# A recurrent block and a mixture of experts on one core: five edits to the order of the work and 16 spare matrix products

## The chip, the cores and the metric

The kernel runs on one core of a Trainium2 chip. The metric is the device time of one execution in microseconds (us); lower is better. The kernel before takes 567.56 us, the median of three runs (567.38 to 568.19). The engines are TensorE (PE, its weight loads PEld), VectorE (DVE), ScalarE (ACT), GpSimd (POOL) and SyncE (SP), which here only sends transfers.

## The reference, cut to what matters

The input x is 2 x 2048 tokens of 128 channels, in fp32, so 4096 tokens. After a layer norm two branches are computed and joined.

```python
xn = layernorm(x)
# s: recurrent block, 16 heads of 8 keys by 8 values
h = rms_norm(xn, ln1);  xx = shift(h) - h            # "difference"
r, k, v = (h + xx*mu_r) @ Wr, (h + xx*mu_k) @ Wk, (h + xx*mu_v) @ Wv
g = silu((h + xx*mu_g) @ Wg)                          # "gate"
decay = exp(-exp(w0 + tanh((h + xx*mu_w) @ wA) @ wB))
# over time, for each head: o = r (S + u k v);  S = decay S + k v
o = group_norm(o) * g
x1 = xn + o @ Wo
s = x1 + gelu(rms_norm(x1, ln2) @ w1) @ w2            # 128 -> 512 -> 128
# g2: 16 experts, each takes its 512 best tokens, plus a shared expert
scores = sigmoid(xn @ gate_w.T);  ids = top_k(scores.T, 512)
eo = (silu(xin @ gw + gb) * (xin @ up_w + up_b)) @ down_w + down_b   # xin = xn[ids]
moe = zeros.at[ids].add(eo * score) + shared(xn)
out = x + s * silu(moe)
```

## The kernel before, in words

The 4096 tokens are cut into 8 segments of 512 (NSEG), channels or heads on the 128 partitions. Each expert works on 512 gathered tokens as well, so nearly every instruction works on a 128 x 512 tile in fp32. A product with 512 columns shows in the profile as two instructions (x2).

**Before the passes** the kernel normalises, finds each expert's 512 tokens by a bitwise search (30 steps), and does segments 0 and 1 of the recurrent branch up to a point, and the shared expert, between the steps of the search. Then TensorE builds the lists of tokens (`list_quarter`, `spread_list`, L1323), VectorE writes the indices (`idx_out`, L737), GpSimd gathers the rows of expert 0 by four indirect transfers (`gather`, L448), and TensorE turns them (`turn_x`, L1334). Between its gathers for experts 0 and 1 GpSimd makes products of key and value for segment 1 (`kv`, L436); the difference xx of segment 3 (`diff`, L428) follows behind all of these.

**The passes.** The rest is a loop written out by hand on every engine: passes p = 1 to 8, each of 8 steps i = 0 to 7. Pass p handles two experts, e0 = 2(p-1) and e0 + 1, four steps each (f = 0 to 3: one quarter of the 512 hidden units a step), beside the scan of segment p, the projections of segment p + 1 and the normalisation and feed-forward of segment p - 1. No engine looks ahead: each runs its own list in order and waits on semaphores.

- *TensorE.* `expert_step` (L1343, L1344) makes the gate and up product of a step; it waits until the weights are loaded (`w_loaded`) and until the hidden product two steps earlier has been made. `expert_down` (L1353) is the down product of the expert before, at steps 0 and 4: 32 instructions into bank pY. Beside them, by step: 0: the value projection (`proj`, L1170) and `center_o` (L1188); 1: `ff2` of two segments back (L1238) and `var` (L1204); 2: key and r projections; 3: `w_out` (L1211); 4: `add_o` half 0 (L1196), and the first decay product; 5: `lora_out` (L1177) and the gate projection; 6: `own` (L1183), which waits until ScalarE has taken the gate out of the bank that both use, and `turn_h2` (L1219), which waits for the first exponential of the decay, as it writes the bank that the decay product leaves; 7: `ff1` (L1230), four products of 512 columns into two banks in turn, so that the third waits for the first gelu; then `add_o` half 1.
- *ScalarE.* `silu_step` (L1041) in each step, and the functions between products. At step 5 it does `rms` (L1009), `decay` (two exponentials, L996 and L998) and then `gate_next` (a silu, L960); at step 6 silu, then `h2_out`; at step 7 four gelus (L1018). Exp, silu, Ln and gelu need different tables, so a change of function costs an instruction ACT_TABLE_LOAD; Copy and Tanh need none here.
- *VectorE.* In each step a `scan` (L557, the recurrence for one of 8 values), `column` (L566: r times state) and `hid_step` (L746, the hidden product of the step before); besides `sum_o` (L594), `mixes` (L549, the five inputs of projections, for segment p + 2), `normalise` (L612, L615) at step 3, `residual` (L620, L624), `kv` (L582) from step 4 on, `own` (L607) at step 7 and `scale_y` (L753).
- *GpSimd.* `diff` of segment p + 2, gathers for two experts ahead, and `scatter` (L457), four indirect transfers that add an expert's rows to the sum in memory. A scatter waits for the landing of the expert's before it.
- *SP.* In each pass: `spread_v` (L362, L365: the values of segment p + 1 go to memory, and come back spread over the partitions, 2 MB), then `load_expert(e0 + 1)` (L354: gate and up weights, 512 KB; L356: down weights, 256 KB), a reload of x (L372) and `load_expert(e0 + 2)`. The weights of an expert lie in one of two buffers, all three signal on `w_loaded`, and a load waits for the down product of the expert two before it (`y_made`), gate and up weights too.

**Pass 8** has no scan. At steps 6 and 7 TensorE does `ff1` and `ff2` of the last segment, and behind them the down product of expert 15. VectorE scales it in one instruction, GpSimd scatters it, SP loads the sum back (L414), and ScalarE and VectorE join the branches.

## Time and profile before

| what | value |
|---|---|
| median of three runs | 567.56 us |
| the profiled execution | 568.85 us |
| its span, first to last instruction | 567.0 us |
| mean granted TensorE clock | 0.931 of full |
| TensorE busy | 450.0 us (79%), 2106 instructions |
| VectorE busy | 400.8 us (71%) |
| ScalarE busy | 256.9 us (45%) |
| GpSimd busy | 280.2 us (49%) |
| TensorE's share of the chain of waits | 59% |

The span is timed from the first to the last instruction of one execution; the execution's own time has some 1.8 us more. The chain of waits is followed back from the last instruction, at each step to what released it. A granted clock of 1.0 is 2.4 GHz, 0.5 is 1.2 GHz; a mean between them is a stretch with both. "issue" as the releaser of a wait means that no engine's instruction released it as far as the profile shows.

### The profile page before, as it was taken

Reading aid. Unit: us, or ns where it says so; the run is one execution under the profiler, and the core shown is the slowest. Engines: PE = TensorE matmul, PEld = TensorE weight load, DVE = VectorE, ACT = ScalarE, POOL = GpSimd, SP = SyncE. Lnnn points to the kernel's source line nnn. Section 1 sums busy time; section 2 is a strip of 40 time slices with the busy share of each in tenths; the row PEclk is TensorE's granted clock in tenths of the full one; section 3 lists DMA queues with packets and bytes.
Section 4 is the critical chain, followed back from the end, with each engine's and each line's share of the span. In section 5 each row is a group of like instructions: output and inputs, shape, how many; then the busy total and the mean of one; then the engine's idle time right before and its main releaser. Section 6 shows DMA issues by size and latency. Waiting matters only on the chain.

```text
span 567.0 us, 6287 instructions
## 1 busy us (share of the span) xinstructions
PE 450.0 (79%) x2106; PEld 263.0 (46%) x2106; DVE 400.8 (71%) x799; ACT 256.9 (45%) x396; POOL 280.2 (49%) x205
## 2 busy tenths in 40 slices
PE   1868778776746889987988998998799899999900
PEld 1443435444532444653753554374365455566600
DVE  7587999988953696596689579659757847725106
ACT  3484443231113465536456455542745555546403
POOL 4960852440029663657277185455717627623340
PEclk9977999998897798998999999899899999999965
DMA  8206760000251831762483193176238304332238
GB/s 224 70 1 151 202 149 0 1 2 19 75 178 50 190 72 25 174 167 36 94 188 79 46 237 83 27 161 176 40 75 206 80 16 105 80 85 33 20 63 251
DMA packets 46784, 55.70 MB, mean 98 GB/s; under 512 B 4832, under 2 KB 39072, under 8 KB 45728
## 3 DMA queue, kind: packets, MB, share of 16 engines
q1 hardware_dynamic: 35488, 46.37, 30.9%
q0 software_dynamic: 11264, 8.92, 10.4%
q8 instruction: 17, 0.28, 0.2%
q14 instruction: 15, 0.12, 0.1%
HBM read 42.43 MB, written 12.85 MB: 97 GB/s over the span
## 4 chain that ended last, share of the span: by engine, by line
PE 59%; ACT 16%; DVE 10%; issue 6%; POOL 5%; DMA 3%; POOLq 0%; SPq 0%; DVEq 0%; ACTq 0%
PE pY L1353 9%; PE pG L1343 8%; PE pU L1344 7%; PE pR L1170 4%; PE pR L1238 4%; PE pO L1196 3%; PE pY L1260 3%; PE pR L1230 2%; PE pG L1249 2%; ACT second L1041 2%; PE pR L1183 2%; PE pU L1250 2%; POOL second L448 2%; ACT L1018 2%; PE pR L1211 2%
## 5 line engine op out<-in xcount | busy, mean ns | idle before, releaser
L457 POOL DMA_INDIRECT moe_sum<-y,idx x64 | 114.9, 1796 | 134.0 <-DVE y L753 119.4
L1041 ACT ACTIVATE second<-pG,ex_bias 128x512 f32<-128x512 f32 x64 | 44.0, 688 | 103.7 <-PE pU L1344 103.6
L557 DVE TENSOR_TENSOR_SCAN state<-dec,state 128x512 f32<-128x512 f32 x64 | 86.3, 1348 | 1.2 <-POOL state L436 1.2
L1343 PE MATMUL pG<-second 128*128 128x512 f32 x128 | 72.5, 650 | 10.8 <-issue 7.0
L746 DVE SCALAR_TENSOR_TENSOR second<-pU,ex_bias,second 128x512 f32<-128x512 f32 x64 | 47.2, 739 | 41.8 <-PE pY L1353 25.9
L1344 PE MATMUL pU<-second 128*128 128x512 f32 x128 | 67.3, 608 | 0.0
L1353 PEld LDWEIGHTS pY<-second 128*128 128x128 f32 x512 | 59.6, 192 | 7.2 <-issue 6.7
L448 POOL DMA_INDIRECT second<-row_table,idx x32 | 38.1, 1190 | 45.1 <-DVE idx L737 36.1
L1353 PE MATMUL pY<-second 128*128 128x128 f32 x512 | 59.8, 275 | 0.0
L566 DVE TENSOR_TENSOR rs<-r,state 128x512 f32<-128x512 f32 x64 | 47.6, 744 | 0.2
L465 POOL TENSOR_TENSOR second<-second 128x512 f32<-128x512 f32 x16 | 20.7, 1298 | 42.3 <-ACT second L1025 42.3
L1343 PEld LDWEIGHTS pG<-second 128*128 128x128 f32 x128 | 22.7, 204 | 40.2 <-issue 32.9
L1344 PEld LDWEIGHTS pU<-second 128*128 128x128 f32 x128 | 25.6, 200 | 33.5 <-issue 33.5
L448 POOL DMA_INDIRECT tmp<-row_table,idx x32 | 35.9, 1121 | 9.3 <-issue 9.3
L1230 PE MATMUL pR<-h2T,w_f 128*128 128x512 f32 x64 | 30.9, 605 | 7.8 <-ACT gl L1018 7.8
L549 DVE SCALAR_TENSOR_TENSOR mix<-xx,vec,hT 128x512 f32<-128x512 f32 x40 | 30.5, 777 | 8.4 <-POOL xx L428 8.4
L1170 PE MATMUL pR<-mix,w_rkvg 128*128 128x512 f32 x64 | 35.8, 660 | 0.0
L1024 ACT ACTIVATE second<-pG 128x512 f32<-128x512 f32 x16 | 9.6, 597 | 48.7 <-PE pY L1260 32.6
L1238 PEld LDWEIGHTS pR<-w_f,gl 128*128 128x128 f32 x256 | 29.8, 192 | 3.8 <-issue 3.8
L582 DVE TENSOR_TENSOR state<-state,k_sb 128x512 f32<-128x512 f32 x48 | 31.1, 689 | 0.1
L1238 PE MATMUL pR<-w_f,gl 128*128 128x128 f32 x256 | 29.9, 275 | 0.0
L594 DVE TENSOR_TENSOR cv<-pO,cv 128x512 f32<-128x512 f32 x8 | 5.5, 689 | 34.3 <-PE pO L1196 34.3
(168 smaller groups left out, 799.1 us busy)
## 6 DMA issues: line engine op xcount, KB each, us to landing
state<-v_dram SPq DMA_DIRECT2D x8, 2048.0 KB, 12.6
second<-in_ex_gu SPq DMA_DIRECT2D x16, 512.0 KB, 3.2
second<-in_ex_dn SPq DMA_DIRECT2D x16, 256.0 KB, 3.5
row_table<-xa SPq DMA_DIRECT2D x8, 288.0 KB, 8.5
state<-in_x SPq DMA_DIRECT2D x4, 512.0 KB, 5.7
v_dram<-v_sb SPq DMA_DIRECT2D x8, 256.0 KB
moe_sum<-y SPq DMA_DIRECT2D x8, 256.0 KB, 2.3
xa<-in_x SPq DMA_DIRECT2D x8, 256.0 KB, 14.4
```

What stands on the lines that cost most here:

```text
L448: G.indirect_dma_start(xg[e % EP][:, q, :], None, rows[:, :], bass.IndirectOffsetOnAxis(ap=idx[:, e * NB + q:e * NB + q + 1], axis=0)).the ...
L457: G.indirect_dma_start(moe_sum[:, :], bass.IndirectOffsetOnAxis(ap=idx[:, e * NB + q:e * NB + q + 1], axis=0), y[:, e % 2, q, :], None, co ...
L557: V.tensor_tensor_scan(kvS[:, i, 1:SEG + 1], dec[c % 2], kvS[:, i, 1:SEG + 1], kvS[:, i, 0:1], ALU.mult, ALU.add).then_inc(scan_done, 1)
L566: V.tensor_tensor(rs[:, i % NRS, :], r_sb[c % 2], kvS[:, i, 0:SEG], ALU.mult).then_inc(rs_ready, 1)
L746: V.scalar_tensor_tensor(hid[:, f, :], pU[f % 2][:, :], ex_bias[:, 1, e * NF + f:e * NF + f + 1], sg[:, f % 2, :], ALU.add, ALU.mult).then ...
L1041: A.activation(sg[:, f % 2, :], pG[f % 2][:, :], ACT.Silu, bias=ex_bias[:, 0, e * NF + f:e * NF + f + 1]).then_inc(sg_ready, 1)
L1170: X.matmul(o[0:LORA, :] if name == "A" else o[:, :], w, mix[:, m, :], start=True, stop=True).then_inc(made[name], 1)
L1230: X.matmul(pR[F_BANK[f]][:, :], w_f1[:, f * P:(f + 1) * P], h2T[:, :], start=True, stop=True).then_inc(made["F"], 1)
L1238: ins = X.matmul(pR[BANK["FO"]][:, b * P:(b + 1) * P], gl[:, f, b * P:(b + 1) * P], w_f2[:, f, :], start=(f == 0), stop=(f == NF - 1))
L1343: X.matmul(pG[f % 2][:, :], wx[:, e % 2, 0, f * P:(f + 1) * P], rhs, start=True, stop=True)
L1344: X.matmul(pU[f % 2][:, :], wx[:, e % 2, 1, f * P:(f + 1) * P], rhs, start=True, stop=True).then_inc(gu_made, 1)
L1353: ins = X.matmul(pY[:, b * P:(b + 1) * P], hid[:, f, b * P:(b + 1) * P], wx[:, e % 2, 2, f * P:(f + 1) * P], start=(f == 0), stop=(f == NF ...
```

## The change

Five edits.

1. **SP.** A load of an expert is split in gate and up weights (`load_gu`) and down weights (`load_dn`), with semaphores of their own. `load_gu(e)` waits only for the gate and up products of expert e - 2, `load_dn(e)` for the down product of e - 2, as before. In a pass `load_gu(e0 + 1)` stands ahead of `spread_v`.
2. **ScalarE and TensorE, the pass.** `gate_next` stands ahead of `decay`; `h2_out` ahead of the silu of step 6. `ff1` and `gelu` are split in two halves of two products: the first at step 7, the second at step 0 of the next pass. `center_o` stands ahead of the value projection, `own` ahead of `turn_h2`, as before. On VectorE `own`, `scan` and `column` of step 7 stand ahead of its hidden product.
3. **GpSimd.** The difference of segment 3 is made between the fourth and fifth product for segment 1 (kv(1,3) and kv(1,4)), ahead of the gather of expert 1.
4. **TensorE at the first gather.** `keep_busy(16)`: 16 products of 512 columns whose result nobody reads, into bank pR[0], between `spread_list` and the first `turn_x`.
5. **The last pass.** `ff1` and `ff2` of the last segment stand behind the down product of expert 15. That product is written to two banks (pY, and pO, which is free by then), scaled block by block (`scale_last`), and each of the four blocks is scattered when it is scaled.

```diff
-                def load_expert(e):
...
+                def load_gu(e):
+                    if e >= 2:
+                        after(sp, gu_made, (e - 1) * NF)
+                    sp.dma_start(wx[:, e % 2, 0:2, :], ...).then_inc(gu_loaded[e % 2], 16)
+                def load_dn(e):
                     if e >= 2:
                         after(sp, y_made, e - 1)
+                    sp.dma_start(wx[:, e % 2, 2, :], ...).then_inc(dn_loaded[e % 2], 16)
@@ SP, pass p
+                    if p >= 2:
+                        load_gu(e0 + 1)
                     if p + 1 < NSEG:
                         spread_v(p + 1)
                     if p >= 2:
-                        load_expert(e0 + 1)
+                        load_dn(e0 + 1)
                         reload_x(p - 2)
                     if e0 + 2 < E:
-                        load_expert(e0 + 2)
+                        load_gu(e0 + 2)
+                        load_dn(e0 + 2)
@@ GpSimd
                 def scatter(e, *blocks):
-                    after(pool, y_ready, e + 1)
+                    if e < E - 1:
+                        after(pool, y_ready, e + 1)
                     after(pool, dram_written, e * 16 * NB)
                     for q in blocks:
+                        if e == E - 1:
+                            pool.wait_ge(last_ready, q + 1)
...
                 kv(1, 3)
+                diff(3)
                 kv(1, 4)
                 gather(1, 0, 1, 2, 3)
...
-                    if p + 2 < NSEG:
+                    if 1 < p < NSEG - 2:
                         diff(p + 2)
@@ VectorE
+                def scale_last():
+                    e = E - 1
+                    after(v, dram_written, e * 16 * NB - 16 * NB)
+                    for b in range(NB):
+                        v.wait_ge(last_made, b // 2 + 1)
+                        half = pY if b < NB // 2 else pO
+                        V.tensor_scalar(y[:, e % 2, b, :], half[:, b * P:(b + 1) * P], xg[e % EP][:, b, e + D:e + D + 1],
+                                        None, ALU.mult).then_inc(last_ready, 1)
...
+                        if i == 7 and c < NSEG:
+                            own(c)
                         if not ahead:
                             scan(p, i)
+                        if i == 7:
+                            column(p, i)
...
-                        if i == 7 and c < NSEG:
-                            own(c)
                         if n == 0:
                             column(p, NRS - 1)
-                        elif i != 1 and not ahead:
+                        elif i not in (1, 7) and not ahead:
...
                 hid_step(*prev(NSTEP))
+                scale_last()
                 block_out(last)
-                scale_y(E - 1)
@@ ScalarE
+                        if i == 0 and p >= 2:
+                            gelu(p - 2, 1)
+                        if i == 6 and not tail:
+                            h2_out(p - 1)
                         if n:
                             silu_step(e, f)
...
                             if i == 5:
+                                gate_next(c)
                                 decay(c)
-                                gate_next(c)
-                        if i == (5 if tail else 6):
+                        if i == 5 and tail:
                             h2_out(p - 1)
-                        if i == (6 if tail else 7):
-                            gelu(p - 1)
+                        if i == 7:
+                            gelu(p - 1, 0)
+                            if tail:
+                                gelu(p - 1, 1)
@@ TensorE
+                def keep_busy(n):
+                    pe.wait_ge(dec_made, 3)
+                    for _ in range(n):
+                        X.matmul(pR[0][:, :], ident[:, :], xnT[:, 0, :], start=True, stop=True)
...
                     for b in range(NB):
+                        half = pO if e == E - 1 and b >= NB // 2 else pY
...
+                        if e == E - 1 and b % 2:
+                            ins.then_inc(last_made, 1)
...
                 spread_list()
+                keep_busy(16)
                 pe.wait_ge(pY_taken, 2 * NSEG)
                 turn_x(0)
...
                         if i == 0:
+                            if p >= 2:
+                                ff1(fin - 1, 1)
+                            center_o(fin)
                             if going:
                                 proj("V", MIX_V, c, ...)
-                            center_o(fin)
...
                         if i == 7:
+                            ff1(fin, 0, ...)
                             add_o(p, 1)
@@ TensorE, the last pass, written out (last = NSEG - 1)
+                    expert_step(e, f)
+                    if i == 0:
+                        ff1(last - 1, 1)
+                        center_o(last)
+                    if f == 0:
+                        expert_down(e - 1)
+                    if i == 1:
+                        ff2(last - 1)
+                        var(last, (taken["F"], last * NF))
+                    if i == 2:
+                        turn_x(e + 1)
+                    if i == 3:
+                        w_out(last, (taken["VAR"], last + 1))
+                    if i == 5:
+                        turn_h2(last, (taken["FO"], last))
+                pe.wait_ge(taken["O"], NSEG)
                 expert_down(E - 1)
+                ff1(last, 0, (taken["WO"], NSEG))
+                ff1(last, 1)
+                ff2(last)
```

## Rows read from the trace of the kernel before

**Rows 1.** Windows: two passes (columns: us; busy and instructions by engine; clock; DMA share; GB/s).

```profile
244.64:293.05 48.41, 43.47 (x191) 24.48 (x191) 36.42 (x65) 25.35 (x36) 27.52 (x19) 0.96 0.49 112
293.05:339.10 46.05, 41.77 (x191) 23.69 (x191) 35.68 (x64) 25.35 (x36) 26.11 (x19) 1.00 0.49 114
```

**Rows 2.** Waits grouped: engine, line, releaser; total us, times, longest.

```profile
PE pR L1183 <- ACT g L960: 13.7, 7, 2.3
...
DVE mix L549 <- POOL xx L428: 8.4, 1, 8.4
...
PE pR L1230 <- ACT gl L1018: 7.8, 8, 1.0
...
PE pG L1343 <- issue: 7.0, 5, 1.9
```

**Rows 3.** Chain of waits: down products at step 4, passes 1, 3, 4, 6, 7, 8.

```profile
198.41 3.57 PE pY L1353 x32
...
295.00 3.57 PE pY L1353 x32
...
341.05 3.57 PE pY L1353 x32
...
437.66 3.57 PE pY L1353 x32
...
482.86 3.57 PE pY L1353 x32
...
518.24 3.58 PE pY L1353 x32
```

**Rows 4.** Timeline of SP's queue, pass 3.

```profile
324.57 0.55 SPq L365 DMA_DIRECT2D state<-v_dram  x1
325.17 0.58 SPq L354 DMA_DIRECT2D second<-in_ex_gu  x1
```

**Rows 5.** Lines L365 and L354 by source: time to landing.

```profile
DMA to landing us min/median/max: 11.9/12.6/13.3
...
DMA to landing us min/median/max: 3.1/3.2/3.9
```

**Rows 6.** Chain of waits inside passes: start us, us, what.

```profile
329.44 0.86 PE pR L1204 x2
...
338.15 0.95 issue
...
450.66 1.76 PE pR L1183 x2
```

**Rows 7.** Timeline of ScalarE, step 5 of pass 2.

```profile
303.40 1.28 ACT L996 ACT_TABLE_LOAD   x1
304.69 0.69 ACT L996 ACTIVATE dec<-pR,vec 128x512 f32<-128x512 f32 x1
...
307.35 0.60 ACT L960 ACTIVATE g<-pR 128x512 f32<-128x512 f32 x1
```

**Rows 8.** Timeline of VectorE, passes 2 and 3.

```profile
292.97 0.73 DVE L746 SCALAR_TENSOR_TENSOR second<-pU,ex_bias,second 128x512 f32<-128x512 f32 x1
...
309.83 0.68 DVE L566 TENSOR_TENSOR rs<-r,state 128x512 f32<-128x512 f32 x1
...
339.69 0.72 DVE L746 SCALAR_TENSOR_TENSOR second<-pU,ex_bias,second 128x512 f32<-128x512 f32 x1
```

**Rows 9.** Timeline of TensorE at the first gather.

```profile
164.05 0.42 PE L1323 MATMUL pU<-second,ident 128*32 128x16 f32 x16
173.34 1.09 PE L1334 MATMUL pY<-ident,second 128*128 128x128 f32 x4 [8.86 <-DMA second<-row_table,idx]
```

**Rows 10.** Chain of waits near the end.

```profile
529.16 3.25 DMA moe_sum<-y,idx
```

**Rows 11.** Timeline of GpSimd near the end.

```profile
540.22 1.55 POOL L457 DMA_INDIRECT moe_sum<-y,idx  x1 [9.52 <-DVE y L753]
```

**Rows 12.** Window from the end of the list on, columns as in rows 1.

```profile
164.00:168.00 4.00, 0.47 (x32) 0.37 (x25) 3.82 (x10) 0.00 (x0) 2.45 (x2) 0.96 0.97 315
```

63 lines of the change are left out of this document (33 added, 30 removed).

## The prediction

> **What bounds the kernel now.** I read the windows by pass first. From one down product at step 4 of a pass to the next, TensorE is busy 41.77 us of 46.05 in the third pass, and VectorE 35.68 [rows 1]: the stretch is bound by TensorE and by what TensorE waits for. In the second pass it is 43.47 of 48.41 for the same 191 instructions, at a mean granted clock of 0.96 instead of 1.00: part of its work ran at the lower level. The grouped waits [rows 2] name TensorE's waits: 13.7 us in 7 times for ScalarE's gate ahead of L1183, 7.8 in 8 for the first gelu ahead of L1230, 7.0 in 5 ahead of L1343 for something with no releaser on an engine. VectorE once waits 8.4 us for GpSimd's difference. The chain of waits [rows 3] runs through TensorE for seven passes, with a down product in each, and ends with two scatters of the last experts. So a microsecond taken from a TensorE wait in a pass counts in full, until VectorE's own chain is reached.
>
> **The change, part by part.**
>
> *Weights first.* SP sends the 2 MB spread of the values at 324.57 and only then asks for the gate and up weights of the pass's second expert, at 325.17 [rows 4]. The weights alone land in 3.2 us, the spread in 11.9 to 13.3 [rows 5]; TensorE begins step 4 only after 0.95 us with no work, at 339.10 [rows 6], which fits weights queued behind the spread. That is the 7.0 us of [rows 2], over five passes. Now this load goes ahead of the spread and waits only for the up product of two experts earlier, at the end of the pass before. The wait goes. SP's next items, the spread and the down weights, are not held up by it: their own signals come later. The spread itself starts later in the pass, since the value product now stands behind two feed-forward products and the centring: three products of 0.86 (L1204 is one such [rows 6]), 2.6 us, and 0.5 for the gelu's table on ScalarE, 3.1 in all. Its reader on VectorE comes about as far into the pass as before, because the same two products stand ahead of it too: by the schedule below spread and reader are 17.0 us apart, against 13.3 at most for landing. I cost this at nothing, with 3.7 us of cover; beyond it, each microsecond is paid six times.
>
> *Gate ahead of the decay.* ScalarE now does rms until 303.4, a table load of 1.28, two exponentials, another load and then the gate, from 307.35 to 307.95; TensorE's L1183 waits for it [rows 7]. TensorE had then waited 2.25, so it came to L1183 at 305.7. With the gate first there is no load before it: it ends at 304.1. The transposes behind it wait for the first exponential, done at 306.1, when TensorE arrives at about 306.6. The six waits of 2.25 in the passes go, 13.5 of the 13.7 us. What is late next is ScalarE's silu of step 6: it stands behind the decay, the h2 copy and the load, and ends at about 40.0 us of the pass, counted from its step 0; VectorE asks for it at 41.3 (rms to silu by the durations of [rows 7]).
> Here a rule can be weighed. The row shows the load at 303.40 lasting 1.28 and the exponential starting at 304.69, nothing beside it [rows 7]. The Trainium skill (ScalarE: Activation LUTs, What ACT_TABLE_LOAD costs) adds a drain of some 1.38 us to each load. Two loads stand ahead of that silu, so by the page it would be 1.5 us late in five passes, and the kernel would take about 531. The trace has the duration for the same thing, 1.29 from start to start; by that the page's drain does not show here, and I give it no chance of its own.
>
> *First feed-forward product halved.* The third product waited 0.97 for the first gelu, eight times, 7.8 us [rows 2]. Now the pass's last step does two products, and the other two follow step 0 of the next, 3 us later: by then two gelus are done. In the last pass all four products stand behind the last expert, off the path (below). All of the 7.8 goes.
>
> *VectorE's order at step 7* (own, scan, column ahead of the hidden product) costs nothing in work. It serves the halves, whose second product wants the bank that own frees.
>
> *What the pass becomes.* The third pass was at full clock: 46.05 - 2.25 - 0.97 - 0.95 = 41.9 for TensorE. The others end there too, if their lost clock (43.47 against 41.77 busy) came from the 2.25 us wait: after such a wait L1183 took 1.76 [rows 6] against 0.86 for one such product. VectorE: from the variance product at 329.44 to the end of the hidden product of step 3 at 339.69 + 0.65 is 10.9 us [rows 6, 8]; TensorE's work over the same stretch, 329.44 to 341.05 without the 0.95, is 10.7. So 0.3 us of wait appears before the down product. From 292.97 + 0.65 to the last column's end, 309.83 + 0.65, VectorE works 16.9 us without a gap [rows 8]; TensorE's work there is 41.9 less the first half, 16.9 too. The two engines come out level: a period of 42.2.
> Down products stood at 198.41 and 437.66, five periods, 239.25 us [rows 3]. Now four of 42.2 and one of 41.9 (no third mix product any more) are 210.7: **28.5 us** gained. 437.66 to 482.86 loses waits of 2.25 and 0.97 and some 1.3 of half clock ([rows 6]: 0.9 in one product, the rest in the next): **4.5**. 482.86 to 518.24 loses 0.97: **1.0**.
>
> *Ahead of the passes.* TensorE ends the list at 164.5 and waits 8.9 us for the first gather, until 173.34, where it resumes at the lower clock: 1.09 us for four transposes, some 0.45 at full clock [rows 9]. The 16 spare products take 16 x 0.86 = 13.8 us, to 178.2, so they overrun the wait by 4.9. From there at full clock: transposes 0.4, centring and value product 1.7, steps 0 and 1 3.4, to 183.8. The difference is ready, so VectorE's 8.4 us wait is gone and the chain is ScalarE's: silu 0.7, three loads, Ln, Exp, silu, two copies, to 191.5; output product 1.2, add 1.0, step 4 1.9, to 195.6, and the hidden product of step 3 at about 196.1. The old down product stood at 198.41: **2.3** gained. Without the spare products the same chain, starting at 173.34 at half clock, comes out 2.7 us sooner: the difference brings the gain, the spare products give about half of it back. GpSimd pays 1.0 us before the second gather, whose rows are wanted only at 186.
>
> *The end.* The scatter of expert 14 lands at 529.16 + 3.25 = 532.4 [rows 10], and that of 15 begins at 540.22 [rows 11], because its product stood behind the whole last feed-forward. Counted from the down product at 518.24: three steps and transposes to 527.4, silu and hidden 528.9, half of the down product 530.7, one scaled block at 531.0. That is before 532.4, so expert 15's scatter begins behind 14's landing, at 532.7: **7.5** gained, and then waits for nothing more. The feed-forward behind it ends near 541, while the last scatter lands at 541.5: covered.
>
> *Sum.* 28.5 + 4.5 + 1.0 + 2.3 + 7.5 = 43.8. The profiled execution took 568.85 (span 567.0), the median 567.56: 525.0 for such an execution, **523.8** for the median.
>
> **The rivals.**
> A. *VectorE binds the pass.* It has no slack in the second half of a pass and 0.3 less than none in the first; each wait that I missed there is paid five times. If each pass takes 43.7 instead of 42.2, the time is 523.8 + 7.5 = 531.3. For it: the two engines come out level. Against: VectorE idles 10 us of the 46 [rows 1], most of it behind TensorE, which gives it back.
> B. *The spare products run at half clock.* The clock stood at 0.96 in the window that opens with the end of the list [rows 12], though the engine idled in it, but what comes before are small products. All of them at half would end at 192.0, 13.8 later: 537.6; a third of them 528.4. The Trainium skill (TensorE: Matmul & The Clock Gate, What's actually happening) has the gate open under activity; by it this stays small.
> C. *A wait is not what it seems.* If step 4 waits for something else than its weights, 7 us stay, less the 0.3 x 5: 529.3.
> D. *Slower: the clock falls under load.* With no idle left in seven passes, TensorE's granted clock might fall instead of hold. Its work there is some 290 us at full clock; each microsecond of work at the lower level costs one more. 43.8 us of it (15%) at the lower level bring the kernel to 567.6, a quarter of it to 596. Against: the third pass held 1.00 while 91% busy [rows 1], and the clock falls in rows only behind waits.
>
> **How the numbers follow.** The forecast has 0.65, A 0.18, B 0.06, C 0.06, D 0.03; 0.02 for gains better than summed beyond the range. The unknown costs reach 4 us below (the spare products' 2.7, 1.3 of waits that vanish) and the range's upper end takes in A and C with some 3 us more: 518.5 to 534.5. About 0.2% (1.1 us) is what a measurement of this kernel can tell from no change. Faster 0.96, same 0.01, slower 0.03.
>
> **What would show it.** Right: no ScalarE wait before the own product (L1183's twin), no gelu wait before the third feed-forward product, down products at step 4 some 42.2 us apart with a clock of 1.00, the first near 196, 16 products of 0.86 between 164.5 and 178.2, expert 15's first scatter directly behind the landing of 14's last. Wrong: a VectorE wait for the spread, periods over 43, products of 1.7 us in the passes, or a span over 534.

## The result, and the profile after

The changed kernel takes **528.95 us** (528.19 to 529.99, four runs) against 567.47 us (567.35 to 568.19) for the kernel before on the same chip: a ratio of 0.932, with an interval of 0.930 to 0.934. Its profiled execution took 529.99 us, with a span of 528.2. The forecast was 523.8, in a range of 518.5 to 534.5.

The grouped waits of the changed kernel (engine, line, releaser; total us, times, longest):

```profile
PE pO L1229 <- DVE rs L580: 2.9, 4, 1.1
PE pY L1394 <- DVE second L760: 2.0, 5, 0.4
```

Nothing answers to the three TensorE waits of [rows 2] any more: no wait for the gate ahead of the own product (now L1216), none for the first gelu ahead of the third product of `ff1` (now L1263), none without a releaser ahead of step 4 (now L1382). In their place are small waits for VectorE. The one ahead of the down product, 0.4 us five times, was forecast at 0.3. The one ahead of `add_o`, 2.9 us in four times, was not forecast.

Windows of passes 1, 3 and 5, from one down product at step 4 to the next (columns as in [rows 1]):

```profile
194.79:240.73 45.94, 43.04 (x190) 23.70 (x190) 37.63 (x64) 25.18 (x37) 26.64 (x18) 1.00 0.57 125
284.82:328.26 43.44, 42.51 (x191) 23.76 (x191) 37.39 (x64) 25.14 (x37) 26.69 (x19) 1.00 0.56 127
371.70:413.42 41.72, 41.62 (x191) 23.95 (x192) 35.15 (x62) 24.78 (x36) 24.84 (x18) 1.00 0.54 122
```

Against [rows 1] the third pass fell from 46.05 to 43.44 us, and the fifth, the first without a difference on GpSimd, to 41.72, with TensorE busy for all but 0.10 us of it. The clock is at 1.00 in all three. VectorE is busy 1.7 us longer than before in the third pass (37.39 against 35.68), with the same 64 instructions. The two windows are not cut at the same instructions of VectorE, so not all of that is comparable; but 1.1 us of it is one instruction, a scan of 2.40 instead of 1.28, shown below. It is where the forecast fell short.

The chain of waits, to be read against [rows 3] (start us, us, what):

```profile
254.76 3.01 DVE state L571
...
298.87 2.34 DVE state L571
...
342.32 2.33 DVE state L571
...
453.33 3.57 PE pY L1394 x32
498.40 3.19 DMA moe_sum<-y,idx
```

Before, every piece of the chain over 2 us in passes 2 and 3 was TensorE's; now VectorE's `scan` at step 7 is such a piece in each of passes 2 to 4 (and in pass 1, with 2.34 us). The last two passes and the scatters behind them carry the chain as they did.

I set the two profiles side by side from three landmarks: the end of the list of tokens (the last row of `spread_list`), the down products at step 4, and the end. The end of the list lies between 162.5 and 166.2 us in the executions profiled here, behind code that no edit touches, so a count from the end of the list is finer than the span. The second column of "after" is another execution of the same kernel, the last run of the study.

| stretch | before, us | gained, forecast | gained, after | gained, after again |
|---|---|---|---|---|
| end of list to the first down product | 34.19 | 2.3 | 2.1 | 2.1 |
| pass 1 to pass 6 (five periods) | 239.26 | 28.5 | 20.6 | 23.0 |
| pass 6 to 7 | 45.19 | 4.5 | 5.4 | 5.4 |
| pass 7 to 8 | 35.39 | 1.0 | 1.2 | 1.2 |
| last such down product to the end | 48.92 | 7.5 | 8.0 | 8.4 |
| sum | 402.95 | 43.8 | 37.5 | 40.2 |

The five periods after are 45.94, 44.09, 43.44, 43.44 and 41.72 us (starts of TensorE's down product in its timeline; forecast four of 42.2 and one of 41.9). All that is missing is missing there.

### The profile page after: what moved, and what is told of

Its sections match the earlier page's. It is cut to its first block, busy times and chain, and to the rows that moved or that the text cites. A ratio compares the mean times of both kernels' runs of the same rounds, so it can differ in the third digit from the quotient of the medians.

```text
span 528.2 us, 6377 instructions
## 1 busy us (share of the span) xinstructions
PE 451.6 (86%) x2138; PEld 263.1 (50%) x2138; DVE 410.3 (78%) x802; ACT 255.4 (48%) x396; POOL 279.5 (53%) x205
## 4 chain that ended last, share of the span: by engine, by line
PE 53%; DVE 24%; DMA 9%; ACT 6%; issue 5%; POOL 2%; POOLq 0%; DVEq 0%; SPq 0%; ACTq 0%
PE pY L1394 7%; PE pG L1382 5%; PE pU L1383 5%; DMA state<-v_dram 5%; PE pR L1271 5%; DVE state L571 5%; PE pR L1203 4%; PE pR L1263 3%; PE pR L1366 3%; DVE rs L580 3%; DVE mix L563 2%; PE pY L1293 2%; PE pO L1229 2%; DVE state L596 2%; PE pG L1282 2%
## 5 line engine op out<-in xcount | busy, mean ns | idle before, releaser
L571 DVE TENSOR_TENSOR_SCAN state<-dec,state 128x512 f32<-128x512 f32 x64 | 93.0, 1453 | 1.2 <-POOL state L446 1.2
L1382 PE MATMUL pG<-second 128*128 128x512 f32 x128 | 67.8, 611 | 2.0 <-DVE second L760 1.9
L1383 PE MATMUL pU<-second 128*128 128x512 f32 x128 | 65.4, 592 | 0.0
L1394 PEld LDWEIGHTS pY<-second 128*128 128x128 f32 x496 | 57.4, 192 | 13.3 <-issue 7.2
L1394 PE MATMUL pY<-second 128*128 128x128 f32 x496 | 58.6, 276 | 3.6 <-DVE second L760 2.0
L458 POOL DMA_INDIRECT second<-row_table,idx x32 | 37.9, 1184 | 43.7 <-DVE idx L751 34.6
L1383 PEld LDWEIGHTS pU<-second 128*128 128x128 f32 x128 | 24.3, 190 | 30.6 <-issue 30.6
L563 DVE SCALAR_TENSOR_TENSOR mix<-xx,vec,hT 128x512 f32<-128x512 f32 x40 | 34.0, 864 | 3.9 <-PE pR L1203 3.5
L1382 PEld LDWEIGHTS pG<-second 128*128 128x128 f32 x128 | 21.0, 190 | 30.8 <-issue 27.1
L1203 PE MATMUL pR<-mix,w_rkvg 128*128 128x512 f32 x64 | 34.4, 637 | 0.0
L1263 PE MATMUL pR<-h2T,w_f 128*128 128x512 f32 x64 | 30.3, 595 | 0.5 <-DVE cv L621 0.5
L1045 ACT ACTIVATE gl<-pR 128x512 f32<-128x512 f32 x32 | 18.3, 596 | 25.1 <-PE pR L1263 25.1
```

Source lines behind the costliest of these rows:

```text
L458: G.indirect_dma_start(xg[e % EP][:, q, :], None, rows[:, :], bass.IndirectOffsetOnAxis(ap=idx[:, e * NB + q:e * NB + q + 1], axis=0)).the ...
L563: V.scalar_tensor_tensor(mix[:, m, :], xx, vec[:, MUS[m]:MUS[m] + 1], hT[:, c, 1:SEG + 1], ALU.mult, ALU.add).then_inc(mix_ready, 1)
L571: V.tensor_tensor_scan(kvS[:, i, 1:SEG + 1], dec[c % 2], kvS[:, i, 1:SEG + 1], kvS[:, i, 0:1], ALU.mult, ALU.add).then_inc(scan_done, 1)
L1203: X.matmul(o[0:LORA, :] if name == "A" else o[:, :], w, mix[:, m, :], start=True, stop=True).then_inc(made[name], 1)
L1263: X.matmul(pR[F_BANK[f]][:, :], w_f1[:, f * P:(f + 1) * P], h2T[:, :], start=True, stop=True).then_inc(made["F"], 1)
L1382: X.matmul(pG[f % 2][:, :], wx[:, e % 2, 0, f * P:(f + 1) * P], rhs, start=True, stop=True)
```

## Experiments

**My theory**, once the result was in: the four waits that were named are gone, and each was worth what the traces show; what is missing is a new hold-up of VectorE by GpSimd at step 7. **Rivals**: that a wait was worth less than its length (another would take its place, so that undoing an edit costs little); that the step 4 wait was not for the weights; that the order of VectorE at step 7, not GpSimd, makes the scan late; and for the stretch at the gather, that the hoisted difference gains and the spare products pay it back, as forecast, or the reverse. Each edit below is against the changed kernel. "From the end of the list" is span less the end of the list: 365.48 us in the changed kernel's first profile, 362.74 in its second. Where I give what an edit costs or gains from there, it is against the 362.74, and it is what one execution showed. Beside it stands the difference of the medians, against 528.95 us.

### Undoing one edit at a time

**u_gate**: the decay ahead of the gate again.

```diff
                             if i == 5:
-                                gate_next(c)
                                 decay(c)
+                                gate_next(c)
```

> The changed kernel (528.95 us) with the decay ahead of the gate again on ScalarE. If TensorE's own time sets every pass, the wait of 2.25 us before the own product comes back six times and with it some 1.3 us of half clock each time: 546 to 550 us. If VectorE sets the passes in which GpSimd's difference runs, most of the 2.25 us is hidden there, since TensorE waits for VectorE's last column anyway: 537 to 543 us. If the gate was no part of the gain: 529.

Measured: 539.77 us, ratio to before 0.949 (0.943 to 0.955); 10.8 us more in the median, 11.9 from the end of the list. TensorE's timeline in a pass, and windows of two passes with the difference:

```profile
344.33 1.12 PE L1216 MATMUL pR<-ruk,headones 128*128 128x512 f32 x2 [2.25 <-ACT g L986]
```

The windows:

```profile
284.86:331.06 46.20, 43.44 (x191) 24.27 (x191) 36.51 (x64) 25.16 (x37) 26.70 (x19) 0.96 0.53 118
331.06:375.56 44.50, 41.74 (x191) 23.69 (x191) 36.58 (x64) 25.12 (x37) 26.69 (x19) 1.00 0.52 123
```

The wait of 2.25 is back to the hundredth. In one of these two passes it takes the clock with it (0.96, and 1.7 us more of busy time for the same 191 instructions), as in the second pass of [rows 1]. Six waits of 2.25 and that loss come to more than 11.9. Where GpSimd's difference runs, part of the wait only takes the place of what the changed kernel loses to VectorE (in the pass at 331.06 VectorE is busy 36.58 us, 0.8 less than in the changed kernel, and the pass is 1.06 us longer, not 2.25).

**u_halves**: all four products of `ff1` at step 7 again.

```diff
-                            if p >= 2:
-                                ff1(fin - 1, 1)
...
                             ff1(fin, 0, (taken["C"], c + 1) if going else (taken["WO"], p))
+                            ff1(fin, 1)
                             add_o(p, 1)
```

(and so in the last pass, with ScalarE's gelus at their old places.)

> The changed kernel with all four first feed-forward products and gelus at step 7 again. If the wait for the first gelu is 0.97 us as it was before: 7 times 0.97, 535.7 us. If the new order on ScalarE has made that gelu later (its silu of step 6 now stands behind the decay, and the gelu's table behind that), the wait is 2.4 us a pass and only partly hidden behind the wait for the last column: 537 to 541 us. If VectorE alone sets the passes: 529 to 530.

Measured: 541.49 us, ratio 0.952 (0.947 to 0.958); 12.5 us more in the median, 15.2 from the end of the list in the profiled execution, which took 543.19. The grouped waits:

```profile
PE pR L1260 <- ACT gl L1045: 14.9, 7, 2.4
```

The wait for the first gelu is not the 0.97 of [rows 2] but 2.4. With the gate first, ScalarE's silu of step 6 stands behind two table loads, as the forecast had worked out, and the gelus stand behind that silu; without the halves TensorE pays for it. The two edits depend on each other: gate-first alone would have moved a good part of its wait from step 6 to step 7.

**u_load**: the gate and up weights behind the spread again.

```diff
                     e0 = 2 * (p - 1)
-                    if p >= 2:
-                        load_gu(e0 + 1)
...
                     if p >= 2:
+                        load_gu(e0 + 1)
                         load_dn(e0 + 1)
```

> The changed kernel with the gate and up weights of a pass's second expert behind the spread of the values again. If they queue behind the 2 MB, TensorE waits at step 4 until some 15 us after the spread is sent, about 3 us in each of five passes: 541 to 547 us. If the wait at step 4 was for something else (the prediction's rival C), nothing changes: 529.

Measured: 533.88 us (533.40 to 539.77, five runs), ratio 0.940 (0.935 to 0.946); 4.9 us more in the median. The profiled execution is the slowest of the five, 539.77 where the others took 533.4 to 534.8, and has 9.2 us more from the end of the list. Its grouped waits:

```profile
PE pG L1381 <- issue: 9.9, 5, 3.6
```

The waits at step 4 without a releaser on an engine come back, five of them, 1.2 to 3.6 us long. So they are waits for weights queued behind the 2 MB spread, and the rival for step 4 falls. The size is less sure. The median lies between the two forecasts (541 to 547, and 529). In the profiled execution the waits come to more than the 7.0 of [rows 2], and the granted clock is 0.97 or 0.98 in three of the five periods, where it is 1.00 in the changed kernel; no trace of one of the four faster executions was kept. So the edit is worth some 5 us here, and up to 9 in one execution.

**u_tail**: the last segment's feed-forward ahead of the down product of expert 15 again.

```diff
                 pe.wait_ge(taken["O"], NSEG)
-                expert_down(E - 1)
                 ff1(last, 0, (taken["WO"], NSEG))
                 ff1(last, 1)
                 ff2(last)
+                expert_down(E - 1)
```

(and on VectorE `scale_last` behind `block_out(last)`, so that its list follows the same order.)

> The changed kernel with the last segment's feed-forward ahead of the down product of expert 15 again (the scaling and scatter by block kept). If the order at the end was worth the 7.5 to 8 us: 535.5 to 537 us. If most of it came from scattering by block: 530 to 532.

Measured: 537.41 us, ratio 0.944 (0.938 to 0.949), 8.5 us more in the median and 7.5 from the end of the list. From the last down product at step 4 to the end it takes 47.54 us, against 40.88 in the changed kernel and 48.92 before: the order is worth 6.7 us there. The other 1.4 is left for the scaling and scatter by blocks, which this kernel keeps, and for whatever else differs in the stretch; it was not tested alone.

By the medians the four undoings cost 10.8 + 12.5 + 4.9 + 8.5 = 36.7 us, beside the 38.5 that the whole change gains. By the profiled executions it is 11.9 + 15.2 + 9.2 + 7.5 = 43.8 beside 40.2, but the second and third of these four are from executions that ran 1.7 and 5.9 us over their medians. So the sum is about the whole, and which side of it is not shown. None of the four was worth nothing, and the gate and the halves are not independent.

### The start: spare products and difference

TensorE's and VectorE's timelines of the changed kernel at the first gather:

```profile
163.07 14.00 PE L1366 MATMUL pR<-xnT,ident 128*128 128x512 f32 x32
176.91 0.60 PE L1373 MATMUL pY<-ident,second 128*128 128x128 f32 x4
```

VectorE's:

```profile
179.33 4.42 DVE L563 SCALAR_TENSOR_TENSOR mix<-xx,vec,hT 128x512 f32<-128x512 f32 x1 [3.49 <-PE pR L1203]
```

The 32 instructions of the spare products take 14.0 us, with a granted clock of 1.00 over the window 163.07 to 176.90: the full level from the start. The transposes behind them take 0.60 instead of the 1.09 of [rows 9]. On VectorE the 8.4 us wait for the difference is gone, but the instruction that stood behind it takes 4.42 us instead of 0.75. It stands beside three products of GpSimd, 179.48 to 183.19.

**u_spare**: without `keep_busy(16)`.

```diff
                 spread_list()
-                keep_busy(16)
                 pe.wait_ge(pY_taken, 2 * NSEG)
```

> The changed kernel without the 16 spare products. If they only overran the wait for the gather, as predicted: 2.7 us less, 526.2. If VectorE's wait for the spread in the first pass absorbs what is gained before it: 0.5 to 1.2 less, about 528. If they pay for themselves by the clock: 529 to 532, with a half clock until about 188 us.

Measured: 528.42 us, ratio 0.930 (0.925 to 0.935). TensorE's timeline:

```profile
166.17 0.42 PE L1356 MATMUL pU<-second,ident 128*32 128x16 f32 x16
175.40 1.08 PE L1373 MATMUL pY<-ident,second 128*128 128x128 f32 x4 [8.82 <-DMA second<-row_table,idx]
176.28 1.91 PE L1221 MATMUL pO<-cv,center 128*128 128x512 f32 x2
177.99 1.91 PE L1203 MATMUL pR<-mix,w_rkvg 128*128 128x512 f32 x2
179.70 1.17 PE L1382 MATMUL pG<-second 128*128 128x512 f32 x2
```

After the idle 8.82 us TensorE runs at the lower level for 4.3 us (granted clock 0.50 from 175.40 to 179.70, 1.91 a product) and is back at the full one (0.99 to 195.57) on its own. The first down product, at 195.57, comes 29.40 us after the end of the list, against 32.07 with the spare products: they cost 2.67 there, the forecast's 2.7. But from the end of the list to the end only 0.9 is gained, and in the median nothing that can be told: in this profile VectorE then waits 1.95 us for the first spread, which comes no sooner. The spare products are a loss of 2.7 us at the gather, and in these two profiles the wait takes most of it back.

**u_diff3**: the difference of segment 3 behind the gather again, the spare products kept.

```diff
                 kv(1, 3)
-                diff(3)
                 kv(1, 4)
...
-                    if 1 < p < NSEG - 2:
+                    if p + 2 < NSEG:
                         diff(p + 2)
```

> The changed kernel with the difference of segment 3 back behind all products for segment 1. The prediction saw VectorE's 8.4 us wait vanish; by that it would come back and step 2 would start 1 us after 184.5, with the kernel at 530 to 532. By the changed kernel's trace the mix behind the difference ended at 183.75 anyway, as it took 4.42 us beside the products, so the hoist bought under 1.5 us: 529 to 530.2.

Measured: 530.13 us, ratio 0.934 (0.927 to 0.940), as the changed kernel. VectorE's timeline:

```profile
183.48 0.75 DVE L562 SCALAR_TENSOR_TENSOR mix<-xx,vec,hT 128x512 f32<-128x512 f32 x1 [8.39 <-POOL xx L438]
```

The wait of 8.39 is back and the mix ends at 184.23; in the changed kernel it ends at 179.33 + 4.42 = 183.75. The first down product comes 32.07 us after the end of the list in both. So while the spare products are there the hoist is worth nothing. With neither (the kernel before) it is 34.19, with the spare products alone 32.07, with the hoist alone 29.40, and with both 32.07. If the other edits count for nothing ahead of the first down product (the kernel before lacks them too, so this is not shown), the hoist would have gained 4.8 us by itself, and the spare products keep all but the 2.1 that they gain without it.

**x_kv**: the five products of key and value ahead of GpSimd's second gather instead of around it.

```diff
                 kv(1, 4)
-                gather(1, 0, 1, 2, 3)
                 kv(1, 5)
...
                 kv(1, 7)
+                gather(1, 0, 1, 2, 3)
```

> The changed kernel with GpSimd's last three products for segment 1 ahead of the gather of expert 1. If the mix of 4.42 us at 179 us is long because it stands beside these three products, it goes back to 0.75 and TensorE's wait of 0.95 us at step 2 goes; the spread of the values still lands at about 199 us and holds VectorE there, so the gain is 0 to 0.5 us: 528.5 to 529. If the spread waits for these products and not for the values' store, it starts and lands earlier too: 526 to 527.5. If the later gather is missed by TensorE at step 2: 529.5 or more.

Measured: 529.65 us, ratio 0.930 (0.925 to 0.936): no difference. VectorE's timeline, then GpSimd's:

```profile
172.40 6.93 DVE L571 TENSOR_TENSOR_SCAN state<-dec,state 128x512 f32<-128x512 f32 x1 [1.18 <-POOL state L446]
```

GpSimd's:

```profile
172.31 1.05 POOL L438 TENSOR_TENSOR xx<-hT 128x512 f32<-128x512 f32 x1
173.31 4.94 POOL L446 TENSOR_TENSOR state<-state,k_sb 128x512 f32<-128x512 f32 x4
```

The mix is back at 0.75 (at 180.17), and the first down product still comes 32.08 us after the end of the list. The victim is now the scan: 1.28 alone, 3.27 in the changed kernel at the same place, 6.93 here. It starts 0.09 us after GpSimd's difference and ends at 179.33, 1.08 us after the last of GpSimd's products (178.25): about a scan's length. GpSimd's products keep their time (1.24 each). One side is held and the other isn't slowed, so this is no shared bandwidth.

### The passes: VectorE and GpSimd at step 7

VectorE, GpSimd and TensorE in the changed kernel at the end of pass 3's steps (start us, us):

```profile
340.97 0.75 DVE L563 SCALAR_TENSOR_TENSOR mix<-xx,vec,hT 128x512 f32<-128x512 f32 x1
341.63 0.69 DVE L621 TENSOR_TENSOR cv<-pR,v_sb 128x512 f32<-128x512 f32 x1
342.24 2.40 DVE L571 TENSOR_TENSOR_SCAN state<-dec,state 128x512 f32<-128x512 f32 x1
344.67 0.69 DVE L580 TENSOR_TENSOR rs<-r,state 128x512 f32<-128x512 f32 x1
```

GpSimd's:

```profile
341.94 1.61 POOL L438 TENSOR_TENSOR xx<-hT 128x512 f32<-128x512 f32 x1
```

TensorE's:

```profile
343.94 1.06 PE L1229 MATMUL pO<-rs,selv 128*32 128x512 f32 x6
345.42 1.05 PE L1229 MATMUL pO<-rs,selv 128*32 128x512 f32 x2 [0.42 <-DVE rs L580]
346.40 1.12 PE L1382 MATMUL pG<-second 128*128 128x512 f32 x2
```

GpSimd's difference needs VectorE's last mix, done at 341.72, and begins at 341.94, ahead of the scan at 342.24. The scan takes 2.40 instead of 1.28, and the column that needs it comes 1.1 us late. TensorE loses more than its 0.42 of wait. The eight instructions of `add_o` (four parts of 32 columns of the array) are through in 1.00 us when all is ready (338.61 to 339.61 in x_mix2, below) and take 2.46 here (343.94 to 346.40); I take it that the last part then runs behind the others and not beside them. Before, the scan stood directly behind that mix. In passes 1, 3 and 4 it began 0.3 us ahead of the difference and took 1.28 (pass 4 of the kernel before, VectorE, then GpSimd):

```profile
353.84 1.28 DVE L557 TENSOR_TENSOR_SCAN state<-dec,state 128x512 f32<-128x512 f32 x1
```

GpSimd's:

```profile
354.14 1.82 POOL L428 TENSOR_TENSOR xx<-hT 128x512 f32<-128x512 f32 x1
```

In its pass 2 the scan was 0.96 ahead and nearly through. In pass 2 of the changed kernel, though, the records have the scan first, and it is held longest:

```profile
254.68 3.08 DVE L571 TENSOR_TENSOR_SCAN state<-dec,state 128x512 f32<-128x512 f32 x1
```

GpSimd's:

```profile
255.04 1.62 POOL L438 TENSOR_TENSOR xx<-hT 128x512 f32<-128x512 f32 x1
```

What stays the same is the end. The scan ends 2.70 to 2.72 us after the start of the difference in passes 1 to 4 here, whether it starts 0.36 us ahead of it or 0.30 behind; in u_gate, where it starts 0.73 or 1.37 behind, it takes 1.98 or 1.33 and ends at the same point. So it is the difference that sets when the scan is done. Pass 2 is 44.09 us long where passes 3 and 4 are 43.44, and its scan takes 0.67 more: the period follows the scan. Which of two records that start within 0.4 us of each other goes first is more than GpSimd's records can tell.

**x_mix**: the last mix directly ahead of the scan, at step 7.

```diff
                             own(c)
+                            if p + 2 < NSEG:
+                                mixes(p + 2, MIX_G)
...
-                            mixes(p + 2, *{3: (MIX_R, MIX_K), 5: (MIX_W,), 6: (MIX_G,)}.get(i, ()))
+                            mixes(p + 2, *{3: (MIX_R, MIX_K), 5: (MIX_W,)}.get(i, ()))
```

> The changed kernel with one thing moved on VectorE: the last mix product of the segment two ahead stands directly before the scan of step 7 (behind own) instead of ahead of own. GpSimd's difference waits for this mix, so the scan now starts before the difference instead of after it. If the scan of 2.4 to 3.1 us beside the difference is what costs the passes 1 to 4 their 1.2 us each over the predicted 42.2, the scan goes back to 1.28, TensorE's wait for the last column goes, and the kernel takes 522.5 to 525 us. If VectorE's own work is simply too much for the pass: 528 to 529.

Measured: 527.42 us, ratio 0.926 (0.921 to 0.932), between the two forecasts; passes 2 to 4 take 42.95 us instead of 43.44. VectorE's timeline, then GpSimd's:

```profile
340.41 1.28 DVE L571 TENSOR_TENSOR_SCAN state<-dec,state 128x512 f32<-128x512 f32 x1
341.72 1.35 DVE L580 TENSOR_TENSOR rs<-r,state 128x512 f32<-128x512 f32 x1
```

GpSimd's:

```profile
340.58 1.94 POOL L438 TENSOR_TENSOR xx<-hT 128x512 f32<-128x512 f32 x1
```

Now the scan is first by 0.17 us and takes its 1.28. The difference is stretched to 1.94, and the column behind the scan, which reads two tiles of SBUF too, is held to 1.35 instead of 0.69. The hold-up goes where the order sends it.

**x_mix2**: the last mix behind the hidden product of step 7, so that scan and column are done when the difference begins.

```diff
                             hid_step(*prev(n))
+                        if i == 7 and p + 2 < NSEG:
+                            mixes(p + 2, MIX_G)
```

(and out of step 6, as in x_mix.)

> The changed kernel with the last mix product of the segment two ahead on VectorE behind the hidden product of step 7, so that GpSimd's difference stands beside neither the scan nor the last column. With the mix ahead of the scan (x_mix) the difference was slowed instead and then stood beside the column (1.35 us instead of 0.69), and a pass still took 42.95. If the meeting of the two engines is all that is missing to the predicted 42.2: down products 42.0 to 42.3 us apart, 523 to 525 us. If VectorE's amount of work is what binds: 42.9 as in x_mix, 526.5 to 528.

Measured: **524.34 us** (523.14 to 525.31), ratio 0.926 (0.924 to 0.928), against 529.55 us and 0.935 (0.932 to 0.937) for the changed kernel in the same series: the best version, by 5.2 us. VectorE's timeline:

```profile
336.24 1.27 DVE L571 TENSOR_TENSOR_SCAN state<-dec,state 128x512 f32<-128x512 f32 x1
337.55 0.69 DVE L580 TENSOR_TENSOR rs<-r,state 128x512 f32<-128x512 f32 x1
...
339.68 2.13 DVE L596 TENSOR_TENSOR state<-state,k_sb 128x512 f32<-128x512 f32 x2
```

The window of such a pass, and the grouped waits:

```profile
280.37:322.92 42.55, 41.73 (x190) 23.54 (x190) 36.96 (x64) 25.13 (x37) 26.79 (x19) 1.00 0.56 126
```

The waits:

```profile
PE pY L1396 <- DVE second L760: 2.0, 5, 0.4
PE pO L1223 <- DVE cv L608: 1.6, 4, 0.7
```

The wait ahead of `add_o` has gone, and TensorE is busy 41.73 us, close to the 41.62 of a pass with no difference. The 42.55 are that, 0.40 ahead of the down product, 0.32 ahead of `center_o` in this pass, and 0.1 of gaps. The 0.32 is the last of the hold-up: the two products of `kv` now meet the difference and take 2.13 instead of 1.29, and `sum_o` behind them is late.

**x_weigh**: x_mix2, with `weigh_own` at step 4 instead of 3, to take 0.4 us off VectorE's list ahead of the down product.

```diff
-                        if c < NSEG and i == 3:
+                        if c < NSEG and i == 4:
                             weigh_own(c)
```

> x_mix2 with VectorE's product for the own term (weigh_own) at step 4 behind the residual instead of at step 3. The hidden product that TensorE's down product waits for then comes 0.67 us sooner. If the 0.40 us wait before each down product is the chain that the prediction gave (0.3), it goes in five passes and nothing takes its place: 521.5 to 523. If VectorE's second half of a pass has no room for it: the same as x_mix2, 523 to 525.

Measured: 524.55 us, ratio 0.925 (0.923 to 0.927): as x_mix2, so the forecast of 521.5 to 523 did not come. TensorE's timeline:

```profile
262.21 1.12 PE L1223 MATMUL pO<-cv,center 128*128 128x512 f32 x2 [0.67 <-DVE cv L608]
```

The wait ahead of the down product goes, and the one ahead of `center_o` grows from 0.32 to 0.67. VectorE's list is level with TensorE's over the pass, so moving this piece only moved the wait.

**x_best**: x_weigh and x_kv together, and no spare products.

> x_weigh without the 16 spare products, and with GpSimd's products for segment 1 ahead of the gather of expert 1. From the end of the list to the first down product of step 4 the changed kernel took 32.07 us and u_spare 29.40; with the earlier spread VectorE's wait for it in the first pass goes too: 518 to 521 us. If the spread still lands as late: 520.5 to 522.5.

Measured: 531.54 us, ratio 0.939 (0.936 to 0.941): 7 us worse than x_mix2, and 9 or more over both forecasts. The timelines of GpSimd (last gather of expert 1), SP and TensorE:

```profile
183.27 0.94 POOL L458 DMA_INDIRECT second<-row_table,idx  x1 [0.30 <-issue]
```

SP's:

```profile
182.17 0.55 SPq L372 DMA_DIRECT2D state<-v_dram  x1
```

TensorE's:

```profile
194.17 1.12 PE L1375 MATMUL pY<-ident,second 128*128 128x128 f32 x4 [10.59 <-DMA second<-row_table,idx]
```

Here the gather of expert 1 is still being issued when the 2 MB spread of the values goes out at 182.17. It lands only at 194.17, 10.9 us after that issue began (the median for these gathers is 3.3 us), and TensorE stands for 10.59 us. In x_kv, with its spare products, the same order of GpSimd cost nothing: there the spread goes out at 185.20, behind the last issue, which is over at 184.26. The three edits were not tried in pairs, so which of them brings the collision about is not separated.

**after_again**: the changed kernel once more, beside the last three.

> The changed kernel once more, beside the three others. 528 to 529.5 us. Its profiled execution had 45.94 us between the first two down products of step 4, and 2.44 us of VectorE's wait for the spread; u_tail, whose first pass is the same, had 44.02. If that was one execution's chance: about 44.0 here. If it belongs to the kernel: 45.9 again.

Measured: 529.55 us (528.83 to 529.98), ratio 0.935 (0.932 to 0.937), level with the first series. Its first period is 43.67 us, where the first profile had 45.94. VectorE's timeline in that first profile shows what the difference is:

```profile
199.74 1.29 DVE L596 TENSOR_TENSOR state<-state,k_sb 128x512 f32<-128x512 f32 x2 [2.44 <-DMA state<-v_dram]
```

The spread, sent at 184.06, took until 199.7, 15.6 us, against 13.3 at most in [rows 5]; here this wait is 0.2. In the other runs it lies between 0.3 and 2.0 us (x_best has none). It changes from execution to execution, so 2.3 of the 3.7 us that the first profile's pass 1 had over 42.2 are not in the change. Why the same transfer took 15.6 us in one execution and 13.4 in the other is open.

## Why the prediction was right, point by point

The sign and the range held, and so did the mechanism of each edit but the one at the gather. One term of the sum was too large, and two of the signs that the forecast named for being wrong came true: periods over 43 us, in passes 1 to 4, and a wait of VectorE for the spread, in pass 1 alone. Both belong to the term for the passes.

- *Weights first*: right. The 7.0 us of waits are gone, and undoing the edit costs 4.9 in the median (9.2 in its profiled execution). The spread was costed at nothing, with 3.7 us of cover: in passes 2 to 7 VectorE never waits for it, in pass 1 it does, by 0.2 to 2.4 us. The forecast's schedule was for a pass in its stride, and pass 1 has less cover: a landing of 13.4 us was just too late there, by 0.19.
- *Gate ahead of the decay*: right. The six waits are gone, and the half clock behind them. The silu of step 6 was forecast ahead of VectorE's need by 1.3 us. ScalarE's timeline has it end at 343.30, and VectorE's next hidden product begins at 345.48 with no wait named: 2.2 us ahead, of which the held scan gives 1.1. The table load ahead of the exponential again lasts 1.28 (the drain that the Trainium skill adds, in ScalarE: Activation LUTs, What ACT_TABLE_LOAD costs, does not show): 

```profile
337.22 0.60 ACT L986 ACTIVATE g<-pR 128x512 f32<-128x512 f32 x1 [0.32 <-PE pR L1203]
337.83 1.28 ACT L1022 ACT_TABLE_LOAD   x1
339.13 0.69 ACT L1022 ACTIVATE dec<-pR,vec 128x512 f32<-128x512 f32 x1
```

- *First feed-forward product halved*: right that all of the wait goes. Its worth beside gate-first was not seen: 12.5 us in the median rather than 7.8, since the gate's edit makes the gelus later. As both edits are in the change, and both waits are gone, the sum does not suffer from it.
- *VectorE's order at step 7 "costs nothing in work"*: this is the sentence that failed. It does cost nothing in VectorE's own work, but it puts the own product between the last mix and the scan, and so lets GpSimd's difference in ahead of the scan. This order alone was not undone; that the meeting with the difference is what costs is shown by x_mix2.
- *What the pass becomes*: the mis-sized term. 42.2 us was forecast for passes 1 to 4, and 28.5 us for the stretch. Measured: 43.44 in passes 3 and 4, 44.09 in pass 2, 43.67 or 45.94 in pass 1, and 41.72 in pass 5, where no difference runs (forecast 41.9). The stretch gained 20.6 in one execution and 23.0 in another. Of the 7.9 us missing in the first, about 2.3 is its long wait for the spread. Of the 5.5 missing in the second, 4.0 came back with the difference out of the scan's way (x_mix2: 26.9 gained in the stretch, with a period of 42.55 in passes 2 to 4). Of the last 1.6, 0.3 a pass in passes 2 to 4 is the held `kv`, and the rest is pass 1, still at 43.24 with a wait of 0.60 for the spread, less the 0.5 by which pass 5 came out shorter than forecast.
- *Ahead of the passes*: the total was right (2.3 against 2.1), and so was the price of the spare products (2.7 against 2.67), but not the gain's place. "The difference brings the gain": with the spare products in, undoing it cost nothing that can be told (u_diff3). The wait of 8.4 us did go, and 3.7 us of it came back inside the mix, held off by GpSimd's three products.
- *6 to 7, 7 to 8, the end*: 4.5, 1.0 and 7.5 forecast, 5.4, 1.2 and 8.0 measured. The scatter of expert 15 does begin behind the landing of expert 14's last, as GpSimd's timeline has it:

```profile
501.86 1.55 POOL L470 DMA_INDIRECT moe_sum<-y,idx  x1 [1.92 <-DMA moe_sum<-y,idx]
```

- *The rivals*: A gave 43.7 us a pass and 531.3 in all, and its period is nearest to what was measured. It had VectorE bind the pass through "each wait that I missed there"; the miss was not a wait in VectorE's list but an instruction made longer by GpSimd. B, half clock in the spare products, is refuted by 14.0 us for 32 instructions; C by u_load, though its total of 529.3 is the one nearest to the 528.95: a coincidence. D is refuted by a clock of 1.00 in the windows of passes 1, 3 and 5, with TensorE busy for 94 to 99.8% of them.
- *The range*: the costs that the forecast names reach down to 523.8 - 4.0 = 519.8, not to 518.5. Nothing hangs on it, as the error was on the other side.

## What to carry to other kernels

When two engines come out level, look at what a third does beside each of their instructions: moving the one that releases GpSimd, so that VectorE's scan is done before GpSimd's elementwise work begins, was worth 5.2 us here with no work removed. Price edits that move the same engine's work together, since none of these, undone alone, cost just the wait that it had removed. A filler that fills an idle stretch is paid for by how far it overruns it: 2.7 us here, for a clock that came back by itself within 4.3.

## What the runs showed of the hardware that I had not expected

The exclusion between VectorE and GpSimd, and its size. A VectorE instruction with two SBUF inputs that meets a two-input product on GpSimd can be held until GpSimd's run of such products is over: the scan took 2.40 to 3.08 us beside one difference, 6.93 beside a difference and four products, and the mix 4.42 beside three, against 1.28 and 0.75 alone. The end is regular: a held scan ends 1.08 to 1.10 us after GpSimd's last product of the run, a held mix or column 0.55 or 0.56. It can go the other way: in x_mix VectorE's scan had begun 0.17 us before the difference and kept its 1.28, and the difference was stretched, from 1.04 alone to 1.94. In x_mix2 both lost: the difference took 1.41, and the two `kv` products beside it 2.13 instead of 1.29. (The 1.61 or 1.62 of the difference in the changed kernel is not such a stretch: it is the same in u_gate, where the scan begins 1.37 us later; the record overlaps by 0.54 that of the scatter ahead of it.) The own product, which reads one of its inputs from PSUM, and the hidden product, with its input in PSUM too, kept their times beside the same work (0.69 and 0.75).

The Trainium skill has a rule for this (SBUF — State Buffer, SBUF: two separate sides): the pair of ports that the two engines share is an exclusive lock, for VectorE's instructions with two SBUF inputs among others, and whichever starts first has it for the whole instruction. The traces agree that a held instruction waits its turn while the other keeps its time. On who comes first they agree only in part: the scan of pass 2 in the changed kernel (0.36 us first by the records, 3.08 long) and the mix of 4.42 (0.15 first) were held all the same. Either GpSimd had the ports before its record starts or the rule is not the whole of it; no run here separates the two. The traces add that VectorE was not let in between GpSimd's products when these were issued back to back.

The second is TensorE's `add_o`: eight instructions on 32-column parts of the array are through in 1.00 us when their inputs are all there, but in 2.46 when the last part has to wait 0.42. So a wait of 0.4 us went with 1.46 us more for the whole, and where the wait is gone (passes 2 to 4 of x_mix2 and of u_gate) nothing of it is left.
